# A transformer kernel: a new order of work with the output projection right behind its block's attention, and the masked states multiplied by GpSimd

## The diff under test

Order, one engine and a few waits.

The arithmetic is the same. TensorE's list is put in a new order: `project_out` of unit a now runs in the step of its own attention, between the hidden blocks 1 and 2 of unit b; the two `logits` stand next to each other ahead of `attend`; hidden block 3 goes to the next step; keys and values, the values' projection, the first transpose of z and the projections of q and k change places. ScalarE's and VectorE's lists follow. The multiplication `spread_states` goes from VectorE to GpSimd, where it stands behind the update of `x_lo` and `x_tok`, which is put off by a step. The ring of banks is handed out in the new order, and a few waits are added or renamed for it.

```diff
@@ -264,10 +264,9 @@
         for g in steps:
             warm_start = g.i if g.i == -2 else None
             warm_ff, warm_hidden = (g.i if n else None for n in WARM_FILL.get(g.i, (0, 0)))
-            for what, u in (("warm_start", warm_start), ("wo", g.b if g.b != U - 1 else None), ("qk", g.f), ("ff", g.c),
-                            ("l0", g.f), ("l1", g.f), ("warm_ff", warm_ff), ("v", g.f), ("h0", g.b), ("h2", g.b), ("h3", g.b),
-                            ("warm_hidden", warm_hidden), ("x0", g.pre), ("warm_x0", warm_start),
-                            ("wo", g.a if g.closing else None)):
+            for what, u in (("warm_start", warm_start), ("ff", g.c), ("h3", g.c if g.c != U - 1 else None), ("v", g.f), ("warm_ff", warm_ff), ("qk", g.f),
+                            ("h0", g.b), ("l0", g.f), ("l1", g.f), ("wo", g.a), ("h2", g.b), ("h3", g.b if g.b == U - 1 else None),
+                            ("warm_hidden", warm_hidden), ("x0", g.pre), ("warm_x0", warm_start)):
                 if u is not None:
                     bank_of[what, u] = G[len(ring) % RING]
                     tenant_before[what, u] = ring[-RING] if len(ring) >= RING else None
@@ -425,6 +424,12 @@
 
             def values_in(f):
 
+                if f % NB == 0:
+                    pe.wait_ge(heads_loaded[f // NB], 16 * (HEADS_IN if f else 1))
+                if f < NB:
+                    ck.wait("x0_dim", f, 2, 2)
+                else:
+                    ck.wait("xdim_stored", f - NB, 2, 2)
                 to = bank("v", f)
                 for n in range(CH):
                     last = mm(to[:, n * P:(n + 1) * P], x_dim[:, f % NB, n * P:(n + 1) * P], weights(f, W_V),
...
@@ -572,55 +576,50 @@
 
             keep_warm("warm_start", -2, 1)
             for g in steps:
-                e = g.quant(2)
-                if g.a is not None:
-                    keys_values(g.a)
-                if g.b is not None and g.b < U - 1:
-                    project_out(g.b)
-                if g.quant(3) is not None:
-                    multiply_quantised(g.quant(3))
-                if g.f is not None:
-                    project(g.f)
                 if g.a is not None:
                     scores(g.a, 0)
+                    keys_values(g.a)
                 if g.c is not None:
                     feed_down(g.c, 0)
                 if g.a is not None:
                     scores(g.a, 1)
-                if g.closing:
+                if g.c is not None and g.c < U - 1:
+                    hidden(g.c, 3)
+                if g.f is not None:
+                    values_in(g.f)
+                keep_warm("warm_ff", g.i, WARM_FILL.get(g.i, (0, 0))[0])
+                if g.b is not None:
+                    transpose_z("z1", g.b, z1, "z1_ready", "z1_transposed")
+                if g.f is not None:
+                    project(g.f)
+                if g.c is not None:
+                    feed_down(g.c, 1)
+                if g.a is not None:
                     attend_states(g.a)
-                    attend(g.a)
+                if g.b is not None:
+                    hidden(g.b, 0)
+                if g.quant(2) is not None:
+                    transpose_quantised(g.quant(2))
+                if g.quant(3) is not None:
+                    multiply_quantised(g.quant(3))
                 if g.f is not None:
                     if g.f == 0:
                         exp_biases()
                     logits(g.f, 1)
-                if g.b is not None:
-                    transpose_z("z1", g.b, z1, "z1_ready", "z1_transposed")
-                if g.f is not None:
                     logits(g.f, 0)
-                if g.c is not None:
-                    feed_down(g.c, 1)
-                keep_warm("warm_ff", g.i, WARM_FILL.get(g.i, (0, 0))[0])
-                if g.f is not None:
-                    values_in(g.f)
-                if g.closing:
-                    project_out(g.a)
+                if g.a is not None:
+                    attend(g.a)
+                if g.more:
+                    transpose_z("z2", g.c, z2, "z2_ready", "z2_transposed")
                 if g.f is not None:
                     transpose_keys(g.f)
-                if e is not None:
-                    transpose_quantised(e)
-                if g.a is not None and not g.closing:
-                    attend_states(g.a)
-                if g.b is not None:
-                    hidden(g.b, 0)
-                if g.a is not None and not g.closing:
-                    attend(g.a)
                 if g.b is not None:
                     hidden(g.b, 1)
+                if g.a is not None:
+                    project_out(g.a)
+                if g.b is not None:
                     hidden(g.b, 2)
-                if g.more:
-                    transpose_z("z2", g.c, z2, "z2_ready", "z2_transposed")
-                if g.b is not None:
+                if g.b == U - 1:
                     hidden(g.b, 3)
                 keep_warm("warm_hidden", g.i, WARM_FILL.get(g.i, (0, 0))[1])
                 if g.pre is not None:
-                if g.f is not None:
-                    squares_and_copies(g.f)
-                for layer, split in ((g.heads_at(), split_heads), (g.split_at(0), split_up)):
-                    if layer is not None:
-                        split(layer)
                 if g.b is not None:
                     l = g.b // NB
 
@@ -701,16 +695,28 @@
                         act.activation(dst[:, :], bank_of["z1", g.b][:, 0:T], ACT.Identity, bias=vec[:, l, V_BE1:V_BE1 + 1],
                                        scale=vec[:, l, V_G1:V_G1 + 1]).then_inc(s["h1_dim_ready"], 1)
                 if g.f is not None:
-                    key_features(g.f, 0)
-                    key_features(g.f, 1)
-                    query_features(g.f, 0)
-                    query_features(g.f, 1)
-                    masked_features(g.f, 0)
+                    squares_and_copies(g.f)
+                for layer, split in ((g.heads_at(), split_heads), (g.split_at(0), split_up)):
+                    if layer is not None:
+                        split(layer)
+                if g.b is not None:
+
+                    ck.wait("ff_down", g.b - 1, 1, 1)
+                    hide(g.b, 0)
                 if e is not None:
 
                     ck.wait("e_transposed", e, 1, 1)
                     ck.wait("e_product", e - 1, 1, 1)
                     act.activation(qT[:, :], bank_of["eT", e][:, 0:T], ACT.Copy).then_inc(s["qT_ready"], 1)
+                if g.f is not None:
+                    key_features(g.f, 0)
+                    key_features(g.f, 1)
+                    masked_features(g.f, 0)
+                if g.b is not None:
+                    hide(g.b, 1)
+                if g.f is not None:
+                    query_features(g.f, 0)
+                    query_features(g.f, 1)
                 if g.f is not None:
                     masked_features(g.f, 1)
                 if g.more:
@@ -722,15 +728,14 @@
                         act.activation(dst[:, g.c % NB, :], bank_of["z2", g.c][:, 0:T], ACT.Identity, bias=vec[:, l, V_BE2:V_BE2 + 1],
                                        scale=vec[:, l, V_G2:V_G2 + 1]).then_inc(s["xdim_stored"], 1)
                 if g.b is not None:
-
-                    ck.wait("ff_down", g.b - 1, 1, 1)
-                    for k in range(FB):
-                        hide(g.b, k)
+                    hide(g.b, 2)
                 if g.pre is not None:
 
                     ck.wait("z0_transposed", g.pre, 1, 1)
                     for dst in (x_hi, x_dim):
                         act.activation(dst[:, g.pre, :], bank_of["x0", g.pre][:, 0:T], ACT.Copy).then_inc(s["x0_dim"], 1)
+                if g.b is not None:
+                    hide(g.b, 3)
...
@@ -778,20 +783,11 @@
                     v.tensor_copy(first, cum[:, (a - 1) % 2, :].rearrange("p (k s) -> p k s", s=SLOTS)[:, :, NH])\
                         .then_inc(s["carry_placed"], 1)
                 ck.wait("carry_placed", a, 1, 1)
+                ck.wait("state_ready", a - 2, 1, 1)
                 if a == 0:
                     dve.wait_ge(s["keep_set"], 2)
                 v.tensor_tensor_scan(cum[:, a % 2, :], keep[:, :], B[:, 0:SEQ], 0.0, ALU.mult, ALU.add)\
                     .then_inc(s["state_summed"], 1)
-
-            def spread_states(a):
...
@@ -953,17 +950,21 @@
                     add_rest(g.b)
                     ck.wait("t1_ready", g.b, 1, 1)
                     norm_stats(t1, 1, lambda: ck.wait("stats1", g.b, CH, CH), "stats1", "mv1")
-                e = g.quant(3)
-                if e is not None:
-                    rescale(e)
                 if g.a is not None:
                     add_states(g.a)
                 if g.f == 0:
                     exp_biases()
+                if g.b is not None:
+                    ck.wait("rstd1", g.b, 1, 1)
+                    ck.wait("z1_transposed", g.b - 1, 1, 1)
```

(71 more changed lines are left out.)

## The program it belongs to

```python
for l in range(6):
    q, k, v = (proj(W[l], b[l]) for W, b in ((Wq, bq), (Wk, bk), (Wv, bv)))   # 16 heads of 8
    Qp, Kp = favor_phi(q, omega[l]), favor_phi(k, omega[l])   # exp(+-x.omega - |x|^2/2): 16 features a head
    # causal linear attention: masked scores inside a chunk, running sums (states) before it
    num = tril(Qp @ Kp.T) @ v + Qp @ kv_pre
    den = tril(Qp @ Kp.T).sum(-1) + Qp @ ksum_pre
    a = (num / (den + 1e-6)) @ Wo[l] + bo[l]
    h1 = layer_norm(out + a, g1[l], be1[l])
    y = relu(h1 @ W1[l] + bf1[l]) @ W2[l] + bf2[l]
    out = layer_norm(h1 + y, g2[l], be2[l])
# beside it, once: int8 rounding of xn by its row maximum, a 128x128 product, rescaled, plus a bias
```

## Where the time went without the edit

| what | value |
| --- | --- |
| time, median of 3 runs (lowest to highest) | 353.57 us (353.12 to 353.71) |
| the profiled execution's own time | 352.2 us |
| its span on the slowest core | 350.4 us |
| PE busy | 319.7 us (91%) |
| DVE busy | 260.5 us (74%) |
| ACT busy | 224.0 us (64%) |
| POOL busy | 193.2 us (55%) |
| granted TensorE clock, by core | 0.981 to 0.993 |

### One profiled run, no edit

How to read it: one execution, slowest core, us unless ns; L and a number is a source line. 1 busy time by engine, 2 the same in 40 slices (tenths; PEclk the granted TensorE clock), 3 DMA queues, 4 the chain that set the end, 5 groups by cost and what they waited for, 6 DMA issues and landing times.

```text
span 350.4 us, 16708 instructions; the slowest of 8 cores (347.0 to 350.4 us)
## 1 busy us (share of the span) xinstructions
PE 319.7 (91%) x7018; PEld 255.8 (73%) x7018; DVE 260.5 (74%) x774; ACT 224.0 (64%) x546; POOL 193.2 (55%) x359
## 2 busy tenths in 40 slices
PE   3989799999999989998999999999999999998683
PEld 2956578787777778777788777777778778777563
DVE  3246967777978858978778978877778858776575
ACT  2166568677668667667678658668668668667031
POOL 5153554574685564684575575574675565572232
PEclk9999999999999999999999999999999999999899
DMA  6300111100111101111100111100110100000001
GB/s 182 96 13 27 31 31 29 29 16 28 28 31 30 31 13 29 28 32 29 31 15 26 31 30 30 30 22 22 28 38 21 32 5 2 5 2 4 18 2 45
DMA packets 11609, 10.24 MB, mean 29 GB/s; under 512 B 1296, under 2 KB 11152, under 8 KB 11536
## 3 DMA queue, kind: packets, MB, share of 16 engines
q1 hardware_dynamic: 11536, 9.19, 10.2%
HBM read 8.66 MB, written 0.52 MB: 26 GB/s over the span
## 4 chain that ended last, share of the span: by engine, by line
PE 57%; POOL 14%; DVE 11%; issue 9%; ACT 7%; DMA 1%; POOLq 0%; DVEq 0%; SPq 0%; ACTq 0%
PE G L548 9%; PE G L418 6%; PE G L421 4%; PE B L498 4%; PE X L458 4%; PE B L486 4%; POOL rstd L1023 3%; PE G L385 3%; PE X L528 3%; PE G L389 3%; DVE z L757 3%; ACT qm L677 2%; PE G L386 2%; PE G L430 2%; PE X L440 2%
## 5 line engine op out<-in xcount | busy, mean ns | idle before, releaser
L677 ACT ACTIVATE qm<-G,e_masked 128x256 f32<-128x256 f32 x192 | 73.7, 522 | 0.0
L701 ACT ACTIVATE h_hi<-X,vec 128x256 fp32r<-128x256 f32 x24 | 13.5, 564 | 69.7 <-PE X L528 69.7
L548 PE MATMUL G<-w,relu 128*128 128x128 f32 x384 | 55.0, 287 | 0.0
L548 PEld LDWEIGHTS G<-w,relu 128*128 128x128 f32 x384 | 46.6, 192 | 11.3 <-issue 11.3
L1021 POOL TENSOR_TENSOR vep<-mv,powers 128x2 f32<-128x2 f32 x52 | 10.3, 198 | 73.4 <-DVE mv L752 73.1
L1060 POOL COPY vbd<-vtok 32x256 f32<-32x256 f32 x96 | 39.4, 411 | 18.7 <-DVE vtok L838 14.2
L757 DVE TENSOR_SCALAR z<-t,mv,rstd 128x128 f32<-128x128 f32 x88 | 31.8, 402 | 21.3 <-POOL rstd L1023 21.3
L1023 POOL TENSOR_TENSOR rstd<-vep,powers 128x2 f32<-128x2 f32 x52 | 36.4, 700 | 4.1
L790 DVE TENSOR_TENSOR st<-cum,cst 128x576 f32<-128x576 f32 x24 | 36.8, 1532 | 0.0
L418 PE MATMUL G<-lin,coef 64*128 64x256 f32 x192 | 34.5, 437 | 0.6 <-ACT lin L643 0.6
L683 ACT ACTIVATE relu<-G,vec 128x256 f32<-128x256 f32 x72 | 31.9, 486 | 4.5 <-PE G L389 4.5
(11 more groups left out here) (112 smaller groups left out, 788.4 us busy)
## 6 DMA issues: line engine op xcount, KB each, us to landing
r<-in_rows SPq DMA_DIRECT2D x20, 112.0 KB, 2.8
w<-in_weights SPq DMA_DIRECT2D x15, 115.0 KB, 2.1
w<-in_weights SPq DMA_DIRECT2D x10, 115.5 KB, 2.1
w<-in_weights SPq DMA_DIRECT2D x10, 96.0 KB, 2.0
w<-in_weights SPq DMA_DIRECT2D x1, 576.0 KB, 7.3
xin<-in_x SPq DMA_DIRECT2D x4, 128.0 KB, 6.0
result<-x_tok SPq DMA_DIRECT2D x4, 128.0 KB, 1.9
r<-in_rows SPq DMA_DIRECT2D x1, 448.0 KB, 5.5
```

The costliest lines, as they stand in the source:

```text
L548: last = mm(to[:, n * P:(n + 1) * P], relu[:, k, n * P:(n + 1) * P], weights(c, W_2 + k * P), start=(k == 0 and n == 0), stop=(k == FB - 1 ...
L677: act.activation(qm[:, g, e, :], bank_of[("l0", "l1")[g], f][:, 0:T], ACT.Exp, bias=e_masked[:, e, f // NB, g:g + 1]).then_inc(s["q_masked ...
```

## Measured

Run time went down by 3.7%.

The changed kernel takes 340.59 us (median; 340.18 to 341.04), the kernel before, run beside it on the same chip, 353.64 us (353.12 to 353.80). The ratio is 0.9634, with a 95% interval of 0.9617 to 0.965: 13 us faster.

The account below looks back on a forecast made before the run. TensorE was taken to bound the full stages. From 353.6 us: minus 4.5 (z1 wait), plus 2 (division wait), minus 2 (end), plus 0.5 (start), about 349.5 us; range 342 to 358 us.

Parts of the forecast that it names:

- TensorE's own work stays, and at most its 1.2 us of idle time in 40 us can be won: Full stages: TensorE is busy 38.78 of 40 us and no matmul goes, so at most some 9 us over 300 us.
- The wait for z1 goes, worth 4.5 us: Full stages: GpSimd makes the inverse deviation first and the first transpose stands later; half the idle time, 4.5 us, is gained.
- The number of switches between tile shapes looks alike: TensorE's lists: switches between small and full tiles look alike before and after, so TensorE's own work stays.
- project_out waits for the division, 2 us in all: New wait for a_dim: division 1.0 us, transpose 0.45 us, covered by about 1.2 us of work; 2 us charged in all.
- GpSimd takes 1.64 us for the masked states and has the room: Masked states cost VectorE 1.53 us a unit; on GpSimd, scaled from 256 to 576 elements, about 1.64 us, with room.
- The end gains 2 us and the start loses 0.5 us: Closing steps: multiplication and states' matmuls run beside the norm, gaining about 2 us; values_in ahead of project costs perhaps 0.5 us.
- The way to the other side: attend_states waits for GpSimd, behind x_lo and x_tok: GpSimd multiplies late, so its loop costs 0.3 us a step over 24 steps, ending near 357 us; slower had 0.36.

## Looking back

### Why the prediction was wrong

The forecast was 349.5 us, the measured time 340.6 us. The side was right, the size was not: 4 us of gain were forecast, 13 measured.

**The main cause of the gain** is the order of the lists as a whole, which takes 0.46 us off each of the full stages' steps: 10.1 of the 12.0 us by which the span is shorter. The place of the output projection is the part that this order cannot do without. Put back into the next step alone, in the new order, it made the kernel 377.2 us, and TensorE then waited 1.39 us a step for the transposes of the first norm's result z1 and the second's z2 instead of 0.04 us (some 0.4 us of it because VectorE's normalisation ran beside more of GpSimd's work), and 0.75 us for the store of the keys. With the projection behind its own attention, TensorE has a hidden block, both halves of the scores, keys and values, half of the way down, another hidden block and the values' projection to do while VectorE and GpSimd make statistics, deviation and normalisation. So z1 can stand behind all of these, the two logits can stand together (2.16 to 1.94 us a step), and the projections of q and k come when x_lo has long been there (1.09 to 0.80 us, some 0.1 us of it because no change of tile shape follows them any more). With the masked states back on VectorE and the new order kept, the kernel took 342.7 us, so GpSimd's part is some 2 of the 13 us.

The 0.46 us can be put together from three savings and one cost. The hidden wait for x_lo was some 0.2 us. A step changes TensorE's tile shape 10 times instead of 13, which at the 0.1 us that a change took ahead of the logits and behind them makes 0.3 us, an estimate. Pauses inside groups fall from 0.22 to 0.04 us. Against these, idle time ahead of groups grows from 0.17 to 0.45 us. That leaves some 0.4 us; of the three, the pauses are the part whose cause is not shown.

That no smaller part does it is shown as far as it was tried. In the old order, joining the logits made the kernel slower (359.3 against 353.3 us), moving the projections behind the scores left it within its uncertainty (352.4 against 353.3 us), and z1 early, with joined logits and with GpSimd's x_tok update out of the way of VectorE's normalisation, gave 352.6 against 353.3 us. Each took its stall away, and another wait took its place. Two rivals were not tried: the output projection behind its own attention in the old order with nothing else changed, and the small changes of the old order all at once.

**Step by step.**

- *TensorE's own work stays, and at most its 1.2 us of idle time in 40 us can be won.* This is the step that failed. In these traces TensorE's idle time is not its waiting time: the projections' wait for x_lo, some 0.2 us a step, is shorter than the drain of the matmuls in front and is counted as busy, and so is the 0.1 us of a change of tile shape. PE's busy time fell by 12.0 us with the same matmuls, and its shown idle time per step went up a little, from 0.39 to 0.49 us. The Trainium skill, page "Perfetto Trace Analysis", section "Identifying the Most-Contended Engine", calls the matmuls' busy share no good measure of how close a kernel is to its limit, because matmuls are pipelined; the trace agrees, with 91% busy before and after.
- *The wait for z1 goes, worth 4.5 us.* The wait went as said, but as idle time it was only 0.17 us a step, 0.04 us after: about 2.8 us over 22 steps. The larger part of the idle time that was read as this wait, 0.22 of 0.39 us a step, was pauses, most of them inside `attend`.
- *The number of switches between tile shapes looks alike.* It does not: TensorE's list changes the shape 13 times a step before and 10 times after. The logits, entered and left once instead of twice, account for two of these and are 0.22 us a step shorter. This is the reason that was given for TensorE's own work to stay, so it belongs to the failed step.
- *project_out waits for the division, 2 us in all.* The mechanism is right and the size too small: 0.33 us a step, 7.2 us over 22 steps. Its two parts came out nearly as counted: division and transposition take 1.52 us (1.45 counted), and the transposes of z2, those of the keys and one hidden block, which stand between, cover 1.31 us of it (195.56 to 196.87 us in TensorE's timeline; 1.2 counted). What failed is the discount: a difference of 0.25 us a step makes 6 us over 24 steps, and 2 us were charged because other waits would shrink with it. The idle time stands there in full. VectorE's timeline after has the first and the last instruction of the division:

```profile
195.66 0.19 DVE L797 TENSOR_SCALAR rden<-B 128x32 f32<-128x32 f32 x1 [0.64 <-PE B L503]
...
196.73 0.45 DVE L806 STREAM_TRANSPOSE a_dim<-a_tok 128x256 f32<-128x256 f32 x1
```

- *GpSimd takes 1.64 us for the masked states and has the room.* It takes 1.31 us, so less than the time scaled up by elements. The Trainium skill, page "GPSIMD Engine Reference", opening paragraphs, calls VectorE roughly twice as fast in elementwise work; this trace does not agree for this operation with its strided result: 1.31 us on GpSimd, on VectorE 1.53 us as it stood, mostly beside GpSimd's work, and 1.20 us in the one turn with GpSimd at rest.
- *The end gains 2 us and the start loses 0.5 us.* Measured: 2.8 us and 0.9 us. The multiplication of 1.47 us and the states' matmuls of 1.19 us are off the closing chain, as forecast. But the move to GpSimd is not the only way there. It brings the end from 41.5 to 39.4 us in the old order; in the new order with the masked states back on VectorE the end takes 39.4 us too, against 38.7 us with both.
- *The way to the other side: attend_states waits for GpSimd, behind x_lo and x_tok.* It did not come: TensorE shows no idle time ahead of `attend_states` in the 20 steps.

What stays open: in the step's account 0.26 us belong to `attend`, which shows pauses of up to 1.1 us before that the profile puts to nothing but "issue", while the scores grew by 0.11 us, with pauses of the same kind (0.04 us a step of idle time). The pauses follow TensorE's count of instructions, not an operand: before, the seven inside `attend` stand 1,791 to 1,793 matmuls and weight loads apart (one in some three steps), while their place among the 64 matmuls of `attend` drifts by seven; where the other cores show them, they stand at the same places. The two after stand 1,793 apart. What makes them, and why they are shorter in the new order, is not shown. Whether the new order avoids these pauses or only moves them was not tried by itself.

### What to carry to other kernels

When one engine is busy all the time, compare the starts of its instructions with those of the same group elsewhere before taking busy time for work: a group that takes 1.09 us in one place and 0.80 us in another is waiting there, or pays for a change of tile shape. Count those changes in both lists before calling them alike. In lists that are tied together by several short loops, a single swap mostly hands the wait to the next loop; ask how much work of the bound engine stands between an operation and the first one that needs its result, and move the operation, not the consumer. Work given to an idle engine still has to be put where it does not run beside the instruction that everything waits for.

### What the runs showed of the hardware that was not expected

VectorE's normalisation (a subtraction and a multiplication by a value for each partition, 128x128, twice) takes 0.60 us with GpSimd at rest. Beside GpSimd's work it took 1.46 us (masked states, in the old order) and, with the inverse deviation first, up to 1.96 us (x_tok, then up_lo; 1.07 us in most steps). With GpSimd's x_tok update and its once-a-layer work put behind the additions to h1 and nothing else changed, the pair took 0.60 us again and the kernel went from 362.5 to 352.6 us.

The Trainium skill, page "SBUF — State Buffer", section "Who interferes with whom", has VectorE and GpSimd share one pair of ports, held by one of them for a whole instruction, and names this kind of VectorE instruction (tensor_scalar) among those that can contend for it; these traces agree: beside the masked states of 1.23 us, the first of the two instructions took 1.24 us and ended 0.08 us behind them. In the new order the collision remains: a single normalising instruction has a median of 0.558 us and a maximum of 1.312 us, against 0.347 and 0.566 us before. It is covered there by TensorE's other work, which waits 0.04 us a step for the transposes.

The masked states alone, moved to GpSimd in the old order, cost 15 us; moved back to VectorE in the new order they cost 2 us. The same move to GpSimd costs time in one order and saves time in the other.
